# Turning the second group's x tiles on TensorE, through a score bank, in an eight-core graph attention kernel

**Profile.** The page is one execution under the profiler, slowest core; times in us unless marked ns, Lnnn a source line. Parts: engine busy times, 40 slices in busy tenths (PEclk is TensorE's granted clock), DMA queues, the critical chain, the costliest instruction groups (busy, mean ns, idle before and its releaser), DMA issues.

```text
span 373.5 us, 5011 instructions; the slowest of 8 cores (366.3 to 373.5 us)
## 1 busy us (share of the span) xinstructions
PE 342.5 (92%) x1727; PEld 298.5 (80%) x1727; DVE 284.2 (76%) x521; ACT 168.7 (45%) x276; POOL 148.8 (40%) x126
## 2 busy tenths in 40 slices
PE   4499899999999999999999899999999999999950
PEld 1397688788888888899988688879988888899940
DVE  2478898977787779348899798767876994667787
ACT  2644484463743244344744363364752232253650
POOL 3530136542075632550596663241064633030181
PEclk9699899999999999999999989999999999999995
DMA  7798976497631348957046988578524535050024
GB/s 180 190 176 150 141 137 209 136 201 148 109 86 43 86 126 169 225 117 109 3 63 107 154 166 176 82 207 148 109 46 151 158 112 170 0 171 14 0 84 170
DMA packets 127608, 46.99 MB, mean 126 GB/s; under 512 B 85536, under 2 KB 122912, under 8 KB 127360
## 3 DMA queue, kind: packets, MB, share of 16 engines
q1 hardware_dynamic: 90128, 28.45, 36.5%
q10 hardware_dynamic: 37456, 18.22, 20.3%
HBM read 35.95 MB, written 8.13 MB: 118 GB/s over the span
## 4 chain that ended last, share of the span: by engine, by line
PE 55%; DVE 12%; DMA 10%; ACT 7%; POOL 6%; issue 5%; SPq 3%; ACTq 1%; DVEq 0%
PE pm L804 28%; PE pu L935 10%; PE pm L935 7%; DMA side<-in_L_gnn_W_left_dram 6%; POOL wr L746 4%; ACT wr L1038 2%; PE pm L823 2%; PE pu L897 2%; DMA side<-in_L_gnn_W_right_dram 2%; PE pc L957 2%; DVE wr L1146 2%; SPq L524 2%; DMA rows<-in_L_gnn_W_lin_dram 2%; PE pc L935 2%; DVE wl L1146 2%
## 5 line engine op out<-in xcount | busy, mean ns | idle before, releaser
L804 PE MATMUL pm<-ht,wr 128*128 128x512 f32 x828 | 197.3, 396 | 4.5 <-DVE gt L1146 2.5
L804 PEld LDWEIGHTS pm<-ht,wr 128*128 128x128 f32 x828 | 156.1, 191 | 38.7 <-DVE gt L1146 4.6
L715 POOL TENSOR_TENSOR rows<-rows 128x384 f32<-128x384 f32 x44 | 49.9, 1152 | 94.7 <-DVE ht L1146 55.0
L1146 DVE TENSOR_TENSOR gt<-pm,gt 128x512 fp32r<-128x512 f32 x48 | 32.7, 684 | 30.9 <-ACT gt L1047 30.8
L1038 ACT CAST wr<-side 128x768 fp32r<-128x768 f32 x40 | 33.3, 833 | 42.5 <-DMA side<-in_L_gnn_W_left_dram 18.1
L746 POOL TENSOR_TENSOR wr<-side,wr 128x768 fp32r<-128x768 f32 x18 | 34.0, 1892 | 43.6 <-ACT wr L1038 43.6
L1047 ACT CAST gt<-pm 128x512 fp32r<-128x512 f32 x48 | 28.0, 582 | 45.8 <-PE pm L804 37.3
L765 POOL TENSOR_TENSOR hs<-rows,hs 128x768 fp32r<-128x768 f32 x16 | 31.7, 2003 | 16.8 <-ACT hs L1006 16.6
L1146 DVE TENSOR_TENSOR wr<-side,wr 128x768 fp32r<-128x768 f32 x22 | 25.5, 1160 | 6.8 <-ACT wr L1038 6.8
L935 PE MATMUL pm<-wl,hs 128*128 128x384 f32 x144 | 27.8, 339 | 0.8 <-DVE wl L1146 0.7
L735 POOL TENSOR_TENSOR col<-col,powers 128x1 f32<-128x1 f32 x16 | 12.3, 771 | 38.8 <-DVE col L1342 20.5
(11 more groups left out here) (134 smaller groups left out, 447.6 us busy)
## 6 DMA issues: line engine op xcount, KB each, us to landing
side<-in_L_gnn_W_left_dram ACTq DMA_DIRECT2D x19, 384.0 KB, 5.1
side<-in_L_gnn_W_right_dram ACTq DMA_DIRECT2D x19, 384.0 KB, 5.3
side<-in_x_dram SPq DMA_DIRECT2D x13, 384.0 KB, 3.6
h_dram<-side SPq DMA_DIRECT2D x12, 384.0 KB, 4.3
rows<-h_dram SPq DMA_DIRECT2D x48, 96.0 KB, 4.7
rows<-in_L_gnn_W_lin_dram SPq DMA_DIRECT2D x40, 96.0 KB, 5.3
rows<-in_L_gnn_W_right_dram ACTq DMA_DIRECT2D x4, 384.0 KB, 3.7
out_dram<-side SPq DMA_DIRECT2D x4, 384.0 KB, 2.6
```

Of the source, the lines that this page charges most:

```text
L715: return nc.gpsimd.tensor_tensor(dst, a, b, op).then_inc(made, 1)
L804: last = nc.tensor.matmul(pm[:, k % M_BANKS, t0 * P:t1 * P], wr[:, k % RING, a, kc, :], ht[:, kc, t0:t1, b, :], start=(kc == 0 and n == 0) ...
L1146: return nc.vector.tensor_tensor(dst, src, hi.bitcast(F32), ALU.subtract)
```

**Old kernel.**

| what | value |
| --- | --- |
| time, median of 3 runs | 373.41 us (373.34 to 377.37) |
| profiled execution: its own time, its span | 375.27 us, 373.5 us |
| TensorE matmul busy | 342.5 us, 92% |
| VectorE, ScalarE, GpSimd busy | 284.2, 168.7, 148.8 us |
| share of the chain that ended last | PE 55%, DVE 12%, DMA 10%, ACT 7%, POOL 6% |
| rows loaded back from DRAM in blocks | 48 transfers of 96 KB, 4.7 us to landing |

**Computes.**

```python
h = jnp.maximum(_layernorm(x, axis=-1), 0.0)
for l in range(2):
    m_left, m_right = h @ W_left[l].T, h @ W_right[l].T
    u_left, u_right = h @ m_left.T / temper, h @ m_right.T / temper
    u = u_left * triu(adj, 0) + u_right * triu(adj, 1).T
    e = jnp.exp(u) * adj
    attention = e / (e.sum(axis=2, keepdims=True) + 1e-10)
    ctx = attention @ (h @ W_lin[l].T + b_lin[l])
    h = relu(layer_norm(ctx, ln_a[l], ln_b[l]))
return x + h
```

**Change tried.** Group 1's tiles are no longer stored to a DRAM scratch tensor and loaded back. A new step, PT, in the list of the first pass over group 0, lets TensorE transpose a normalized tile in two halves of three blocks into bank 3 of the score memory, and ScalarE copies each half to `rows`. The second half waits for the copy of the first. Tiles 2 and 3 of group 1 are now loaded, and normalized, in that pass and no longer in the first part. The identity moves from `us` to `ebd`, which GpSimd clears after the last turn. All five lists are ordered anew, and other weight subtractions go to VectorE. The reloads of the second layer's groups stay as they were.

```diff
-LOW_ON_VECTOR = ((3, 4, 5, 6, 7, 8, 9, 10, 11,), (0, 2, 4, 5, 9, 10,), (2, 3, 6, 7, 8,), (0, 1, 4, 7, 8, 10, 11,))
+LOW_ON_VECTOR = ((2, 5, 6, 7, 8, 9, 10, 11,), (0, 3, 11,), (1, 2, 4, 5, 6, 7, 8, 11,), (0, 1, 9,))
 FIRST_STEPS = """
-    V.0 X.0.1 X.1.1 VD.2 N.0.1 N.1.1 VS.0 X.2.1 N.2.1 V.1 X.3.1 N.3.1 P.0 P.1 P.2 VD.3 V.2 VD.4 M.0.0.2 VS.1 VS.2 X.0.2
-    P.3 M.1.0.2 V.3 X.1.2 VS.3 M.0.2.4 M.1.2.4 VD.5 V.4 VD.6 WL.0 WB.0 V.5 A VS.4 WT.0 WBL.0 VS.5 WA.0 SA.0 SA.1
+    X.0.1 V.0 X.1.1 N.0.1 N.1.1 X.2.1 VS.0 P.0 P.1 WL.0 V.1 VD.2 X.3.1 N.2.1 N.3.1 M.0.0.2 VS.1 P.2 VD.3 X.0.2 P.3 VS.2
+    WL.1 M.1.0.2 V.2 VD.4 M.0.2.4 A M.1.2.4 V.3 V.4 X.1.2 WL.2 VD.5 WB.0 WT.0 WBL.0 VS.3 WA.0 VD.6 VS.4 M.2.0.4 M.3.0.4
...
 PLAIN_STEPS = """
-    TX.1.1 SA.0 HK.0.5 UC.0 UC.1 U.0 U.1 HP.0.2 HA.0.d+b HP.0.5 VX.1 HK.0.1 TX.0.1 EX HA.0.c+b S.5 HP.0.1 EM HP.1.2
+    HK.0.5 HP.0.5 S.5 HP.0.1 U.0 U.1 UC.0 UC.1 HP.1.2 HP.1.1 HA.0.d+b PT.0 HP.0.2 HK.0.1 PT.1 HP.0.6 HP.0.3 HK.0.6 VX.1
+    VX.2 XL.2.1 HH.0.11 HK.1.1 HP.0.7 X.2.1 VX.3 N.2.1 PT.2 HH.0.12 T.0 X.3.1 N.3.1 HA.0.c+b EM EX HP.1.5 HA.1.d+b
+    HL.0.12 HP.1.4 HA.0.t+b TL.2 TL.0 T.2 PT.3 HL.0.11 VS.2 HP.1.6 EP VD.2 HH.0.22 HL.0.22 HP.0.4 T.3 HK.1.5 HP.1.3
...
-        ident = us[:, 0:2, :].rearrange("p t j -> p (t j)")
+        ident = ebd[:, 0, :]
...
         def load_side(engine, n):
 
             if n == K_SIDES + STAGES or n == K_SIDES + STAGES + 1:
-                engine.wait_ge(n_stored[n % STAGES], norm_count(1, 2 + n % STAGES))
+                engine.wait_ge(slot_turned, slot_count(2 + n % STAGES))
...
-                    if kind == "N":
-
-                        t = step[1]
-                        X = G + step[2]
-                        if first + step[2] > 0:
-                            sp.wait_ge(x_norm, tile_count(X, t + 1))
-                            sp.dma_start(tile_rows(h0, X, t), row_slot(X, t)).then_inc(n_stored[t % 2], 16)
                     if kind == "XL":
 
                         t = step[1]
-                        X = N + 1 if t < 2 else G + step[2]
-                        sp.wait_ge(n_stored[t % 2], norm_count(N, 2 + t) if t < 2 else norm_count(X, t - 2))
-                        load_rows(X, t)
+                        sp.wait_ge(slot_turned, slot_count(t - 2))
+                        load_rows(G + step[2], t)
...
-                        if first + 2 < PER:
-                            sp.wait_ge(n_stored[t % 2], norm_count(X, t))
-                            source, at = h0, X
-                        else:
-                            if first < PER:
-                                sp.wait_ge(stored[t % 2], 32 * (X - PER) + 16 * (t // 2) + 16)
-                            source, at = h1, X - PER
-                        load_turned(rows[:, t, :], tile_rows(source, at, t), h_loaded[t])
+                        if first < PER:
+                            sp.wait_ge(stored[t % 2], 32 * (X - PER) + 16 * (t // 2) + 16)
+                        load_turned(rows[:, t, :], tile_rows(h1, X - PER, t), h_loaded[t])
...
+                    elif kind == "PT":
+
+                        t = step[1]
+                        pe.wait_ge(x_norm, tile_count(1, t + 1))
+                        pe.wait_ge(u_joined, pair_count(G, 2, 2))
+                        for half in range(2):
+                            wait_from(pe, turned_kept, slot_count(t) - 2 + half)
+                            for j in range(KC // 2):
+                                kc = half * KC // 2 + j
+                                last = nc.tensor.transpose(pu[:, 3, j * P:(j + 1) * P],
+                                                           row_slot(1, t)[:, kc * P:(kc + 1) * P], ident)
+                            last.then_inc(slot_turned, 1)
...
+                    elif kind == "PT":
+
+                        t = step[1]
+                        act.wait_ge(s_split, 4 if t >= 2 else 2)
+                        for half in range(2):
+                            act.wait_ge(slot_turned, slot_count(t) - 1 + half)
+                            nc.scalar.copy(rows[:, t, half * HALF:(half + 1) * HALF], pu[:, 3, 0:HALF]).then_inc(
+                                turned_kept, 1)
```

More of the change, by code:

```diff
@@ L92 @@
 FIRST_STEPS = """
-    V.0 X.0.1 X.1.1 VD.2 N.0.1 N.1.1 VS.0 X.2.1 N.2.1 V.1 X.3.1 N.3.1 P.0 P.1 P.2 VD.3 V.2 VD.4 M.0.0.2 VS.1 VS.2 X.0.2
-    P.3 M.1.0.2 V.3 X.1.2 VS.3 M.0.2.4 M.1.2.4 VD.5 V.4 VD.6 WL.0 WB.0 V.5 A VS.4 WT.0 WBL.0 VS.5 WA.0 SA.0 SA.1
-    M.2.0.4 M.3.0.4 S.0 WL.1 V.6 VS.6 WC.0 VD.7 WL.2 N.0.2 XL.2.2 SL.0 WCL.0 VD.8 R.1 R.0 WB.1 WT.1 SY.0 WBL.1 M.4.0.4
-    M.5.0.4 V.7 N.1.2 XL.3.2 VS.7 WA.1 VS.8 WCL.1 R.2 SX.0 VD.9 V.8 R.3 S.1 WC.1 M.6.0.4 WT.2 VD.10 V.9 M.7.0.4 VS.9
-    VS.10 V.10 WB.2 X.2.2 S.2 M.8.0.4 SY.1 VD.11 S.3 X.3.2 VD.12 N.2.2 V.11 WBL.2 RL.1 VS.13 VS.11 M.9.0.4 V.12 VD.13
@@ L98 @@
-    VS.12 VD.14 SL.1 N.3.2 WA.2 WCL.2 WC.2 M.10.0.4 V.13 M.11.0.4 RL.0 RL.3 S.4 V.14 SX.1 VS.14 VL VD.16 RL.2 VD.15
+    X.0.1 V.0 X.1.1 N.0.1 N.1.1 X.2.1 VS.0 P.0 P.1 WL.0 V.1 VD.2 X.3.1 N.2.1 N.3.1 M.0.0.2 VS.1 P.2 VD.3 X.0.2 P.3 VS.2
+    WL.1 M.1.0.2 V.2 VD.4 M.0.2.4 A M.1.2.4 V.3 V.4 X.1.2 WL.2 VD.5 WB.0 WT.0 WBL.0 VS.3 WA.0 VD.6 VS.4 M.2.0.4 M.3.0.4
+    WCL.0 WC.0 V.5 VD.7 VS.5 R.1 V.6 R.0 VS.6 WT.1 S.0 M.4.0.4 SA.0 WB.1 SA.1 M.5.0.4 VD.8 N.0.2 V.7 SY.0 WBL.1 VL WA.1
+    SX.0 VS.7 WCL.1 WC.1 S.1 M.6.0.4 VD.9 V.8 VD.10 S.2 VS.8 R.2 R.3 M.7.0.4 V.9 VD.11 SL.0 VS.9 WT.2 VS.10 V.10 SY.1
@@ L99 @@
+    VS.13 M.8.0.4 SX.1 VD.12 M.9.0.4 WBL.2 VS.11 WA.2 VS.12 V.11 WB.2 WCL.2 VD.13 S.3 M.10.0.4 V.12 SL.1 WC.2 V.13
+    M.11.0.4 N.1.2 S.4
 """
 PLAIN_STEPS = """
-    TX.1.1 SA.0 HK.0.5 UC.0 UC.1 U.0 U.1 HP.0.2 HA.0.d+b HP.0.5 VX.1 HK.0.1 TX.0.1 EX HA.0.c+b S.5 HP.0.1 EM HP.1.2
-    HK.1.1 HA.1.d+b HP.0.3 HK.0.6 HA.0.t+b HP.1.1 T.0 HP.0.6 SA.1 VX.2 HL.0.22 HH.0.12 TX.3.1 HP.1.4 TL.0 HL.0.11
-    HL.0.12 HK.1.4 TX.2.1 HP.0.7 EP HP.1.5 HH.0.22 HK.1.5 HP.1.6 HH.0.11 T.3 ET HK.1.6 TL.3 TL.1 TL.2 T.1 HH.1.11 adj
@@ L106 @@
[L106 to L110, removed]
@@ L111 @@
-    VD.16
+    HK.0.5 HP.0.5 S.5 HP.0.1 U.0 U.1 UC.0 UC.1 HP.1.2 HP.1.1 HA.0.d+b PT.0 HP.0.2 HK.0.1 PT.1 HP.0.6 HP.0.3 HK.0.6 VX.1
+    VX.2 XL.2.1 HH.0.11 HK.1.1 HP.0.7 X.2.1 VX.3 N.2.1 PT.2 HH.0.12 T.0 X.3.1 N.3.1 HA.0.c+b EM EX HP.1.5 HA.1.d+b
+    HL.0.12 HP.1.4 HA.0.t+b TL.2 TL.0 T.2 PT.3 HL.0.11 VS.2 HP.1.6 EP VD.2 HH.0.22 HL.0.22 HP.0.4 T.3 HK.1.5 HP.1.3
+    TL.3 SA.0 SA.1 ET VS.4 VS.5 TL.1 HA.1.e+b HK.1.6 CP.0 HL.1.11 T.1 HL.0.21 VD.3 HK.1.4 HA.1.c+b HH.1.11 VS.3 V.2
+    HH.0.21 VS.6 HH.1.12 CP.1 C.0 HP.1.7 SY.0 HA.1.t+b V.3 M.0.0.4 HL.1.12 XL.3.1 M.1.0.4 VD.5 VS.7 SL.0 HH.1.22
@@ L112 @@
+    HH.1.21 HL.1.22 V.4 VD.6 V.5 VD.7 HL.1.21 CE.0 CE.1 VD.4 M.2.0.4 C.1 V.6 adj M.3.0.4 F.0 SX.0 F.1 RL.1 SY.1 S.0
+    M.4.0.4 FA.0 VD.8 V.7 VD.9 M.5.0.4 C.2 FA.1 V.8 VD.10 V.9 CE.2 RL.0 S.1 VD.11 M.6.0.4 M.7.0.4 V.10 VD.12 VS.8 SX.1
+    FA.2 VS.9 VS.10 CE.3 S.2 F.2 F.3 C.3 M.8.0.4 V.11 VS.11 CP.2 VD.13 A FA.3 S.3 M.9.0.4 V.12 CP.3 VD.14 V.13 VD.15
+    VS.12 VS.13 M.10.0.4 RL.2 M.11.0.4 V.14 VS.14 SL.1 VD.16 RL.3 S.4
 """
 CHANGE_STEPS = """
-    TX.1.1 TX.0.1 UC.0 UC.1 HP.0.5 HK.0.5 HK.0.1 T.0 S.5 HK.0.6 HP.0.1 U.0 U.1 HA.0.d+b HA.0.c+b WL.0 EX EP EM TX.3.1
@@ L117 @@
[L117 to L121, removed]
@@ L122 @@
-    S.0 M.4.0.4 VD.8 FA.1 CE.2 VS.5 S.1 M.5.0.4 VS.7 WCL.1 VS.8 V.7 WC.1 WA.1 RL.1 VD.9 F.2 CP.2 V.8 VD.10 M.6.0.4 CE.3
-    VS.9 CP.3 V.9 VD.11 S.2 C.3 V.10 M.7.0.4 M.8.0.4 V.11 F.3 VS.10 S.3 WB.2 RL.2 WT.2 VD.12 WBL.2 FA.2 VD.13 RL.3
-    M.9.0.4 M.10.0.4 VS.11 VS.12 V.12 WCL.2 WC.2 VD.14 FA.3 M.11.0.4 V.13 A V.14 VS.13 VD.15 WA.2 S.4 VX.3 VS.14
+    TX.1.1 UC.0 SA.0 WL.0 SL.0 U.0 HK.0.5 S.5 UC.1 HK.0.1 HK.0.6 HP.0.5 HP.0.1 HP.0.2 HP.0.6 TX.0.1 EX HA.0.d+b EP U.1
+    EM HP.0.3 HP.0.7 SA.1 SL.1 HA.0.c+b HA.0.t+b HL.0.22 HH.0.12 TX.3.1 HH.0.22 TL.0 T.0 HP.1.1 HH.0.11 HK.1.1 ET T.1
@@ new lines @@
+    CP.0 HP.0.4 CP.1 T.2 T.3 HK.1.6 HP.1.2 SY.0 TL.1 HH.1.11 HP.1.6 TX.2.1 HA.1.d+b VS.3 HL.0.11 HL.0.12 TL.2 HK.1.4
+    TL.3 VX.3 HP.1.4 WA.0 HH.0.21 C.0 HL.0.21 VX.2 HP.1.5 VX.1 HA.1.t+b HA.1.e+b HK.1.5 HP.1.7 SX.0 HH.1.21 HH.1.22
+    HL.1.11 WA.1 HA.1.c+b HL.1.12 HL.1.22 HL.1.21 CE.0 CE.1 HH.1.12 HP.1.3 M.0.0.4 SY.1 SX.1 C.1 V.3 M.1.0.4 WT.0 VD.5
+    WL.1 WB.0 F.0 V.4 C.2 VS.4 CP.2 VD.6 F.1 WBL.0 FA.0 FA.1 M.2.0.4 M.3.0.4 VS.5 RL.0 V.5 VD.7 V.6 WC.0 WB.1 WT.1 VS.6
+    VD.8 VS.9 VS.10 WL.2 WCL.0 WBL.1 CP.3 adj S.0 M.4.0.4 CE.2 M.5.0.4 V.7 V.8 WA.2 VS.7 VS.8 VD.9 WCL.1 S.1 WC.1 VD.10
@@ L125 @@
+    F.2 M.6.0.4 S.2 V.9 M.7.0.4 C.3 CE.3 F.3 RL.3 V.10 M.8.0.4 RL.1 VD.11 WB.2 WT.2 WBL.2 VD.12 RL.2 M.9.0.4 V.11 VS.11
+    VD.13 VS.14 FA.2 S.3 M.10.0.4 VS.12 WCL.2 V.12 A FA.3 WC.2 VD.14 M.11.0.4 V.13 V.14 VS.13 S.4 VD.15
 """
 NEXT_STEPS = """
-    V.12 FA.3 HP.0.5 SA.0 UC.0 UC.1 S.5 U.0 U.1 VD.14 EM VD.15 HK.0.1 TX.0.1 HP.0.2 HP.1.2 HA.0.d+b HK.0.5 EX HK.0.6
-    TX.3.1 SL.0 FA.0 adj HK.1.1 HP.0.1 VX.1 VX.2 EP HH.0.11 HP.1.1 HA.0.c+b HA.1.d+b VX.3 V.14 TX.2.1 HL.0.11 HH.0.12
```

(47 more changed lines are left out.)

**Outcome.** The edit cost 2.0% of the run time.

The changed kernel takes 381.69 us (median of 4 runs, 380.26 to 383.86) against 373.38 us: ratio 1.0198, 95% interval 1.0151 to 1.0244. (The ratio compares all runs of both kernels; the quotient of the two medians is 1.022.) The interval lies above 1 and holds 1.02: the kernel is slower, and whether by more than 2% is not settled. The profiled execution took 380.26 us, with a span of 378.5 us on its slowest core; before it was 375.27 and 373.5 us.

A forecast was written before the change was run, and what follows sets the result against it. TensorE was taken to set the pace: 6.3 us added for turns against 7.5 us saved (3, 2 and 2.5), about 1 to 2 us less, so 371.5 us, 8 in 10 between 365 and 377.

The forecast's parts named there:

- what left (stores, reloads, VectorE's turns): VectorE's turns (0.96 us each), four stores and blocked reloads that leave were mostly work beside TensorE's path.
- The turns' own price: On TensorE: four tiles of six transposes, 3.5 us, plus second halves waiting for ScalarE's copies, 2.8 us; together 6.3 us.
- The way to slower that was named: Product stage: TensorE waits 2 us each for tiles 2 and 3, lower clock behind, 381 us; over 2% slower 0.11.
- The start: First normalizations and copies ahead of the load issue: first projection about 4 us before 18.82, counted as 3 us.
- less waiting and slow running with lighter traffic: First stage: with fewer transfers, 1.84 us of TensorE waiting and 1.6 us of slow running should half go: 2 us.
- The other lists: Other new lists and the changed split of subtractions save 2.5 us, estimated from how little waiting TensorE has left.

**Why the prediction was wrong.**

The forecast was 371.5 us, 365 to 377, a little faster; measured were 381.69 us, slower by 2.0%.

**The main cause.** The first product stage, 25.1 us long before (median of the cores), takes 34.3 us. On TensorE's own path in the changed kernel that is the four turns, 7.7 us with their waits, and one wait of 1.1 to 1.8 us for a late copy of ScalarE. Beside it lies a second route that is nearly as long, VectorE's and ScalarE's: tiles 2 and 3 of x are now loaded and normalized inside the stage, both engines meet those tiles in the order of the list, and the exponent and the sums that the last products need stand behind them. With the transposes left out alone the ratio to before stayed 1.0197 (stage 33.0 us; 31.0 and 31.4 on the two cores that kept a granted clock of 0.87 to 0.88); with the two loads left out alone it was 1.0147 (33.5 us); with both left out it was 1.0011 and the stage 27.1 us.

**The step that failed.** The prediction priced what came by TensorE's time alone: 6.3 us for the turns. It put nothing into its sum for tiles 2 and 3 being loaded and normalized in the stage, and counted the new lists as a gain of 2.5 us. It did not follow what the new order asks of VectorE and ScalarE. Before, group 1 was normalized in the first part, and the exponent was masked 1.8 us after the summed scores (median of the cores); now it is 13.7 us. With the turns and the loads both left out it is still 8.0, so about half of the delay comes with the new order, the copies and the late statistics and normalizations themselves. With the turns gone TensorE stood 4.42 us for a VectorE sum, and part of what it had saved went into a granted clock of 0.51 behind that stop. The prediction also took what left (stores, reloads, VectorE's turns) for work beside TensorE's path; no run parts this from the rest.

The Trainium skill, "PSUM — Partial Sum Buffer", section "Engine vs sequencer instructions", says that the queues of ScalarE, VectorE and GpSimd are strict FIFO. The trace agrees: in the run without turns (core 6) VectorE idled 2.39 us for x ahead of tile 3's statistics at 91.85, and the next sum, whose product had ended on TensorE at 89.93, ran at 94.06.

**The turns' own price.** Forecast 6.3 us, transposes and the wait for ScalarE's copy between the halves; read 7.7 us. The two halves of a tile start 1.1 to 1.4 us apart: the copy takes 0.48 us as forecast, but TensorE's idle time ahead of the second half is 0.62 to 0.90 us, and the first turn waited 0.93 us for the bank. The mechanism was right and this term was too small by 1.4 us. That miss alone does not decide the outcome: with the turns left out altogether the kernel was no faster.

**The way to slower that was named**, TensorE waiting 2 us for each of tiles 2 and 3 with a lower clock behind it, had the right stage and, by chance, the right time (381 us), but the wrong engine. On the profiled core TensorE's idle time ahead of the turns was the scores' bank and the copies, none of it tile 2's or 3's normalization; on the others that was 0 to 1.2 us in all. VectorE stood for the tiles, 2.7 to 4.5 us on the eight cores, and ScalarE 0.2 to 2.6 us for VectorE behind it.

**The start.** Forecast: the first projection about 4 us earlier by the new head of the list, 3 us of it kept as the third and fourth tile still had to come, and 2 us more from less waiting and slow running with lighter traffic (half of 1.84 and 1.6 us would be 1.7). Measured: 14.5 against 18.6 us for the first projection, and a lead of 4.0 us at the first block product. The sum is near, but its parts are not. Of the head's lead 1.3 us were left at the second stretch of projections (20.2 against 21.6 us): the third tile's turn, which stood ahead of the first projection before and stands behind it now (0.88 us), and the wait for the fourth tile's normalization (1.47 us on the profiled core) took most of the rest. With the head alone in the kernel before the first projection came 3.7 us earlier, and 1.6 us were left at the first block product. The other 2.7 us of the 4.0 were won while the weights stream in, where TensorE's waits fell from 3.6 to 1.9 us (medians) and the granted clock stayed at 1.00; whether by lighter traffic, the rest of the order or the other split of the subtractions was not parted.

**The other lists.** Counted as 2.5 us of gain, without rows. With the turns and the loads both left out the stage is still 2.0 us longer than before, so there the lists gave nothing back. Taking this, the 7.7 us of the turns and the 4.0 us won at the start, the sum would be 5.7 us of loss; the medians of the traces show 4.6 us at the first projection behind the stage and 5.2 at the last stretch of projections.

**What stays open.** What makes up those 2.0 us was not tried: the exponent, masked 8.0 us after the summed scores (86.48 to 94.50), and the late copy (1.92 us of TensorE's waiting) point to the order and the copies on ScalarE. The traces differ by less (5.0 us in the span of the slowest core) than the medians of the times do (8.3 us), because the profiled execution of the kernel before was 1.9 us above its median and that of the changed one 1.4 us below.

**What to carry to other kernels.**

When work moves off a memory path, follow every engine that now has to stand in order for it, not only the one that does the new work: here the loads that moved made a second route nearly as long as that of the turns. Where two routes through a stage are nearly equal, taking one away shows almost nothing; a cause that is judged by one such run would be missed, so take both away as well. A turn through a bank in two halves costs its round trip to the copying engine, 1.1 to 1.4 us a tile here. Setting other work between the halves took that wait away where it was tried, but moved copies behind other work of ScalarE, and the kernel got slower (1.0280 against 1.0198).

**What the runs showed of the hardware.**

Six fp32 transposes of 128x128 back to back took 0.88 us, three took 0.49 us. The median duration of one was 273 ns in the rows of the tile that is turned. The Trainium skill, "TensorE: Matmul & The Clock Gate", section "Part 4: PE-mode transpose", gives about 275 ns in one kernel's context, for bf16; the trace agrees, for fp32.

In the run without turns a stop of TensorE of 4.42 us was followed by a product of 3.25 us in place of 1.72, at a granted clock of 0.51 over a stretch of 8 us, near the lower of the two levels, 1.2 GHz. Six of the eight cores of that run had 0.50 to 0.63 in this stretch and two 0.88 and 0.87, with the same program and stops of 4.2 to 4.8 us. Shorter waits differed too: in the changed kernel, with waits of at most 1.75 us in the stage, the profiled core stayed at 1.00, but with the two loads left out one core waited 1.78 us and its next product took 3.07 us, at a granted clock of 0.55 between 106 and 108 us.
